# Delta rule: the block inverse's upper levels as 32 and 64 wide tiles, a new order of work, an announced loop return, and row sums on VectorE

## The diff under test

The levels work on tiles of the array, one matmul for each unit and each 32 (or 64) wide block, at the block's own rows and columns; the mask is needed for level 4 alone, and the level's products are copied by VectorE (copy_product, copy_t) and ScalarE (copy_x). The loops of all engines announce their return branch. The squares of k and of the gated output are each one ScalarE operation, and VectorE sums their rows. The sums of q's squares move from bank 3 to bank 1. The orders of TensorE, VectorE, ScalarE and GpSimd change.

```diff
+        def rounds(engine, n):
+            return nc.Fori(0, n, engines=bass.OrderedEngineSet([engine.engine]), hint_back_edge=True)
...
                 def square_z(s):
                     act.wait_ge(z_ready.sem, z_ready.after(s))
-                    act.wait_ge(f_steps.sem, f_steps.before(s))
-                    for u in range(U):
-                        last = nc.scalar.activation(Zsq[:, u, :], Z[:, u, :], ACT.Square, accum_out=ssz[:, u:u + 1])
-                    last.then_inc(z_squared.sem, 1)
+                    act.wait_ge(z_summed.sem, z_summed.before(s))
+                    nc.scalar.activation(Zsq[:], Z[:], ACT.Square).then_inc(z_squared.sem, 1)
...
+                def sum_z(s):
+                    dve.wait_ge(z_squared.sem, z_squared.after(s))
+                    dve.wait_ge(f_steps.sem, f_steps.before(s))
+                    nc.vector.tensor_reduce(ssz[:], Zsq[:], AX.X, ALU.add).then_inc(z_summed.sem, 1)
...
+                def copy_product(s, l):
+                    dve.wait_ge(at_ready.sem, at_ready.step(s, l - FIRST + 1))
+                    if l == 4:
+                        ins = nc.vector.tensor_tensor(Lv[:], bank[2][:, 0:P].rearrange("p (u n) -> p u n", u=U),
+                                                      mask32[:].rearrange("p (a n) -> p a n", a=1).broadcast_to([P, U, 32]), ALU.mult)
+                    elif l == 5:
+                        ins = nc.vector.tensor_copy(W5[:], bank[3][:, 0:P].rearrange("p (u n) -> p u n", u=U))
+                    else:
+                        ins = nc.vector.tensor_copy(W6[64:P], bank[2][64:P, 0:U * 64].rearrange("p (u n) -> p u n", u=U))
+                    ins.then_inc(masked.sem, 1)
+
+                def copy_t(s, l):
+                    dve.wait_ge(tx_ready.sem, tx_ready.step(s, l - FIRST + 1))
+                    if l == 4:
+                        for r, at in ((0, 0), (32, 32), (64, 0)):
+                            last = nc.vector.tensor_copy(T6[r:r + 32, :, at:at + 32],
+                                                         bank[3][r:r + 32, 2 * P:3 * P].rearrange("p (u n) -> p u n", u=U))
+                    else:
+                        last = nc.vector.tensor_copy(T6[32:64, :, 0:32], bank[3][32:64, P:2 * P].rearrange("p (u n) -> p u n", u=U))
+                    last.then_inc(t_copied.sem, 1)
...
                         weigh_y(s, c)
+                        sum_o(s)
+                        sum_k(s)
+                        copy_norms(s)
                         update_state(s)
-                        sum_o(s)
-                        copy_norms(s)
+                        copy_product(s, 4)
                         gate_o(s)
-                        mask_level(s, 4)
+                        copy_t(s, 4)
                         convolve(s, 1)
+                        sum_z(s)
                         scale_v(s, c)
+                        copy_product(s, 5)
                         convolve(s, 2)
-                        mask_level(s, 5)
+                        copy_t(s, 5)
+                        copy_product(s, 6)
                         make_am(s, c)
                         convolve(s, 3)
-                        mask_level(s, 6)
                         convolve(s, 4)
                         add_out(s, c)
...
+                def tile(dst, at, n, lhs, rhs, k, m):
+                    for u in range(U):
+                        last = nc.tensor.matmul(dst[m:m + lhs.shape[-1], at + u * n:at + (u + 1) * n], lhs[:, u], rhs[:, u],
+                                                start=True, stop=True, tile_position=(k, m))
+                    return last
...
+                        for r in range(0, P, 32):
+                            last = tile(bank[2], 0, 32, A[r:r + 32, :, r:r + 32], T[r:r + 32, :, r:r + 32], r, r)
+                    elif l == 5:
+                        pe.wait_ge(t_copied.sem, t_copied.step(s, 1))
+                        settled()
+                        for r in (0, 64):
+                            last = tile(bank[3], 0, 32, A[r:r + 32, :, r + 32:r + 64], T6[r:r + 32, :, 0:32], r, r + 32)
+                    else:
+                        pe.wait_ge(t_copied.sem, t_copied.step(s, 2))
+                        pe.wait_ge(x_copied.sem, x_copied.step(s, 1))
+                        settled()
+                        last = tile(bank[2], 0, 64, A[0:64, :, 64:P], T6[0:64], 0, 64)
+                    last.then_inc(at_ready.sem, 1)
...
+                    if l == 4:
+                        for r in (0, 32, 64):
+                            tile(bank[3], 2 * P, 32, x[r:r + 32, :, r:r + 32], Lv[r:r + 32], r, r)
+                        for r in range(0, P, 32):
+                            last = tile(bank[2], 2 * P, 32, Lv[r:r + 32], x[r:r + 32, :, r:r + 32], r, r)
+                    elif l == 5:
+                        tile(bank[3], P, 32, x[32:64, :, 32:64], W5[32:64], 32, 32)
+                        for r in (0, 64):
+                            last = tile(bank[3], P, 32, W5[r + 32:r + 64], x[r + 32:r + 64, :, r + 32:r + 64], r + 32, r)
+                    else:
+                        last = tile(bank[2], 0, 64, W6[64:P], x[64:P, :, 64:P], 64, 0)
+                    last.then_inc(tx_ready.sem, 1)
...
-                with pe.Fori(0, HP) as q:
+                with rounds(pe, HP) as q:
                     for c in range(NC):
                         s = q * NC + c
                         next_W = 48 * (q + 2) if c == NC - 2 else None
                         meet_state(s, c, s)
                         project(s, c, 0, next_W)
+                        turn_k(s, c)
                         solve(s, c)
                         project_gate(s, c, s, 32 * (q + 2) if c == 2 else None)
                         outputs_of_y(s, c)
-                        turn_k(s, c)
+                        sum_squares(s)
                         state_of_y(s, c)
-                        sum_squares(s)
+                        multiply_at(s, c, 4)
                         project(s, c, 1, next_W)
-                        multiply_at(s, c, 4)
+                        multiply_tx(s, c, 4)
                         sum_decays(s, c, q + 1 if c == NC - 1 else q)
                         turn_v(s)
-                        multiply_tx(s, c, 4)
                         project(s, c, 2, next_W)
+                        multiply_at(s, c, 5)
                         multiply_kq(s, c)
-                        multiply_at(s, c, 5)
+                        multiply_tx(s, c, 5)
                         project(s, c, 3, next_W)
-                        multiply_tx(s, c, 5)
-                        turn_z(s, exp_ready.after(s))
                         multiply_at(s, c, 6)
                         project(s, c, 4, next_W)
+                        turn_z(s, exp_ready.after(s))
+                        project(s, c, 5, next_W)
+                        multiply_tx(s, c, 6)
                         output(s, 16 * (q + 2) if c == 2 else None)
-                        multiply_tx(s, c, 6)
-                        project(s, c, 5, next_W)
```

More of the change, by code:

```diff
@@ L270, in delta_rule @@
         rq = sb("rq", [P, RING, U])
-        Lv = sb("Lv", [P, SOLVED, U, P])
+        Lv = sb("Lv", [P, U, 32])
+        T6 = sb("T6", [P, U, 64])
+        W5 = sb("W5", [P, U, 32])
+        W6 = sb("W6", [P, U, 64])
+        mask32 = sb("mask32", [P, 32])
         S = sb("S", [P, U, P])
@@ L327, in _ @@
                     nc.gpsimd.memset(t[:, 2:RING], 0.0)
-                for t in (S, vecB, Acc, Tm, vecB_all):
+                for t in (S, vecB, Acc, Tm, T6, vecB_all):
                     ins = nc.gpsimd.memset(t[:], 0.0)
                 ins.then_inc(rows_cleared, 1)
-                for l in range(SOLVED):
-                    nc.gpsimd.tensor_copy(Lv[:, l, :, :], ident[:].rearrange("p (a n) -> p a n", a=1).broadcast_to([P, U, P]))
             @block.tensor
@@ L388, in _ @@
                 nc.vector.memset(Sel[:, H:H + 2, :], 0.0)
+                lm = level_mask[:].rearrange("p (m n) -> p m n", n=BLK)
+                for m in range(1, 4):
+                    a, o = (lm[:, 0], ident[:, BLK:2 * BLK]) if m == 1 else (mask32[:, 0:BLK], mask32[:, BLK:32])
+                    if m > 1:
+                        dve.wait_ge(mask_steps, 2 * (m - 1))
+                    nc.vector.tensor_tensor(mask32[:, 0:BLK], a, lm[:, m], ALU.add).then_inc(mask_steps, 1)
+                    nc.vector.tensor_tensor(mask32[:, BLK:32], o, ident[:, 32 * m + BLK:32 * m + 32], ALU.add).then_inc(mask_steps, 1)
                 dve.wait_ge(ab_ready, 1)
@@ L533, in delta_rule @@
         x_in = per_slot("x_in", 32, 0)
[L534 to L537, removed]
+        at_ready = per_slot("at_ready", SOLVED, 0)
+        masked = per_slot("masked", SOLVED, 0)
+        tx_ready = per_slot("tx_ready", SOLVED, 0)
+        x_copied = per_slot("x_copied", 3, 0)
+        t_copied = per_slot("t_copied", 2, 0)
         Wg_in = sem("Wg_in")
@@ L644, in inverse_from_memory @@
```

(131 more changed lines are left out.)

21 lines of the change are left out of this document (11 added, 10 removed).

## What the kernel has to compute

```python
def step(S, inp):
    qt, kt, vt, gt, bt = inp
    S = S * jnp.exp(gt)[..., None, None]
    v_old = jnp.einsum('bhk,bhkv->bhv', kt, S)
    delta = (vt - v_old) * bt[..., None]
    S = S + jnp.einsum('bhk,bhv->bhkv', kt, delta)
    ot = jnp.einsum('bhk,bhkv->bhv', qt, S)
    return (S, ot)
...
o = o * jax.nn.silu(gate)
o = o * jax.lax.rsqrt(jnp.mean(o * o, axis=-1, keepdims=True) + EPS) * o_norm_w
o = o.reshape(b, t, VAL_DIM) @ W_o
```

## Baseline

| what | value |
|---|---|
| median of three runs | 3133.55 us (3131.15 to 3133.93) |
| profiled execution | 3131.31 us, span 3129.1 us |
| TensorE busy over the span | 2743.3 us (88%), 16071 matmul records |
| VectorE, ScalarE, GpSimd busy | 1800.6 us, 1457.5 us, 1021.4 us |
| 400 to 1600 us of the span (loop): TensorE, VectorE, ScalarE, GpSimd | 1167.74, 794.20, 798.61, 662.78 us of 1200 |
| granted TensorE clock in that stretch | 0.99 |
| one slot, from one state product (799.95 us) to the next (824.72 us) | 24.77 us |
| in it, TensorE's six stretches of levels 4 to 6 | 0.84, 1.73, 0.84, 1.73, 0.84, 0.84 us |

### One profiled run, no edit

The page is one execution under the profiler, slowest core; times in us unless marked ns, Lnnn a source line. Parts: engine busy times, 40 slices in busy tenths (PEclk is TensorE's granted clock), DMA queues, the critical chain, the costliest instruction groups (busy, mean ns, idle before and its releaser), DMA issues. The chain is left out here.

```text
span 3129.1 us, 56290 instructions
## 1 busy us (share of the span) xinstructions
PE 2743.3 (88%) x16071; PEld 2121.3 (68%) x16071; DVE 1800.6 (58%) x4601; ACT 1457.5 (47%) x4052; POOL 1021.4 (33%) x3016
## 2 busy tenths in 40 slices
PE   3999999999999999999999759683999963799995
PEld 3798998998989989989899635441333322455553
DVE  3666666666667666667676341354665656434335
ACT  1676666666666667666666411032545531011110
POOL 2455554555555555555555220100000002000001
PEclk7999999999999999999999879895999986899998
DMA  1111111111111111111111010102222303000000
GB/s 47 39 43 47 42 43 39 42 46 43 35 47 42 46 37 42 46 43 36 47 43 39 16 42 0 37 0 31 38 42 47 51 12 103 1 0 0 0 0 27
DMA packets 253715, 108.20 MB, mean 35 GB/s; under 512 B 119392, under 2 KB 245728, under 8 KB 253376
## 3 DMA queue, kind: packets, MB, share of 16 engines
q1 hardware_dynamic: 253376, 104.30, 14.3%
HBM read 63.68 MB, written 23.59 MB: 28 GB/s over the span
## 5 line engine op out<-in xcount | busy, mean ns | idle before, releaser
L964 DVE SCALAR_TENSOR_TENSOR dr_conv<-PS,dr_cw,dr_conv 128x256 f32<-128x256 f32 x1185 | 571.8, 483 | 316.7 <-ACT dr_conv L818 288.5
L1097 PE MATMUL PS<-Xc,dr_Wp 128*128 128x262 f32 x1584 | 441.4, 401 | 24.3 <-DMA dr_cw<-in_conv_w 19.7
L818 ACT ACTIVATE dr_conv<-PS,dr_cw 128x256 f32<-128x256 f32 x395 | 191.5, 485 | 289.6 <-PE PS L1097 265.5
L1980 PE MATMUL PS<-XT,ex_W 128*128 x640 | 289.9, 597 | 30.7 <-PEq L1967 30.7
L1097 PEld LDWEIGHTS PS<-Xc,dr_Wp 128*128 128x128 f32 x1584 | 275.3, 194 | 54.9 <-DMA dr_cw<-in_conv_w 21.3
L1230 PE MATMUL PS<-dr_Xm,dr_Lv 128*128 128x64 f32 x1560 | 268.0, 274 | 0.0
L196 POOL TENSOR_TENSOR n_rstd<-n_rstd,half 128x16 f32<-128x16 f32 x4 | 11.6, 2896 | 779.5 <-DVE n_rstd L165 779.5
L1774 DVE TENSOR_REDUCE at_mx<-PS 128x1 f32<-128x128 f32 (+7 forms) x256 | 180.7, 751 | 123.9 <-PE PS L1649 123.9
L726 POOL TENSOR_TENSOR dr_Db<-dr_Db,dr_Dm 32x14 f32<-32x14 f32 (+6 forms) x896 | 228.4, 255 | 70.6
L1755 ACT ACTIVATE at_PT<-PS 128x512 f32<-128x512 f32 (+3 forms) x384 | 169.9, 488 | 170.9 <-PE PS L1676 133.0
L722 POOL TENSOR_TENSOR dr_Dm<-dr_Db 32x14 f32<-32x14 f32 (+6 forms) x896 | 224.6, 251 | 60.1
(11 more groups left out here) (233 smaller groups left out, 5773.4 us busy)
## 6 DMA issues: line engine op xcount, KB each, us to landing
dr_am<-dr_AM SPq DMA_DIRECT2D x64, 256.0 KB, 2.3
dr_Tm<-dr_t SPq DMA_DIRECT2D x64, 256.0 KB, 2.9
dr_Xm<-dr_x SPq DMA_DIRECT2D x64, 256.0 KB, 3.5
dr_Wp<-in_L_W_qkv SPq DMA_DIRECT2D x96, 64.0 KB, 1.9
at_qs<-at_QP SPq DMA_DIRECT2D x96, 64.0 KB
at_ks<-at_QP SPq DMA_DIRECT2D x96, 64.0 KB
ex_W<-in_w SPq DMA_DIRECT2D x1, 2560.0 KB, 15.6
dr_Wg<-in_L_W_ab SPq DMA_DIRECT2D x18, 128.0 KB, 3.4
```

What stands on the lines that cost most here:

```text
L818: nc.scalar.activation(conv[:, kind, hh::2, :], bank[i % 2][:, 0:B * CW].rearrange("p (b n) -> p b n", b=B)[:, :, 0:P], ACT.Copy, scale=cw ...
L964: ins = nc.vector.scalar_tensor_tensor(out, src[:, :, j:j + P], cw[:, hh, kind, j:j + 1], out, ALU.mult, ALU.add)
L1097: last = nc.tensor.matmul(bank[i % 2][:, 0:B * CW].rearrange("p (b n) -> p b n", b=B), Wp[:, k, kind, hh, :], Xc[:, (c + 2) % NC, k, :, :] ...
L1980: last = nc.tensor.matmul(bk[:], w[:, k, e, :], XT[:, k, ds(n * 4 * P, 4 * P)], start=(k == 0), stop=(k == KD - 1))
```

## A guess before measuring

TensorE was taken to bound the delta rule, with slots of 24.77 us. Slots of 24.2 us save 36 us over 65 and the returns 28 us, giving 3070 us (2985 to 3165).

## Measured

New time over old: 1.0313, so slower.

The changed kernel takes 3230.41 us (median of 4 runs, 3228.74 to 3232.58), against 3132.35 us before: a ratio of 1.0313, 95% interval 1.0295 to 1.0331. It is 98 us slower.

A forecast was written before the change was run, and what follows sets the result against it.

The forecast's parts named there:

- The returns: At the loop's return, announcing the branch removes most of TensorE's about 4.3 us in "issue"; seven returns give back about 28 us.
- The tiles: In the levels, 144 tile records need 4.5 to 5.3 us instead of 6.82; TensorE alone saves 1.5 to 2.3 us per slot.
- The forecast's way to a slower kernel: Tile records take 40 ns or more, answers come later, VectorE's chain makes a slot 25.7 us; with the returns 3165 us.
- the sum for the new order: Sixth projection waits for fourth convolution, behind decay products and level 6's copy: slot 24 to 25 us, taken as 24.2.
- The row sums moved to VectorE: On VectorE, they cost about 0.65 us each on the same chain to the sixth projection.
- ScalarE's relief: Moving the row sums to VectorE relieves ScalarE, which is off the path; no size given.

## Afterwards

### Why the prediction was wrong

The forecast was a gain of some 62 us, to 3070 us; the kernel became 98 us slower, 3230 us.

The main cause: in the new order TensorE's sixth projection of a slot comes too early. It waits 1.80 us in every slot for VectorE's fourth convolution, which stands behind the copy of level 6's product (copy_product) and the decay products (make_am), and behind this wait TensorE's clock falls in most slots: in the slot from 1188.04 us the granted clock behind the wait was 0.67, and the output took 3.2 us instead of 1.8. Moving that one projection behind the output took the kernel from 3230 to 3096.7 us, and doing the convolution ahead of the copy of level 6's product and of the decay products took it to 3111.7 us. With seven matmuls that nobody needs in the place of the wait the clock stayed at full, and the kernel took 3153.6 us.

The accounts of the 98 us, from runs and slots, where "at full clock" is a slot whose granted clock was 1.00:

| part | us | from |
|---|---|---|
| announced return | -39 | the kernel before with it alone: 3093.4 us |
| slot at full clock, 25.58 instead of 24.77 us, over 65 slots | +53 | windows and starts of slots |
| lower clock behind the wait, 27.08 on the mean instead of 25.58 us, over 65 slots | +98 | starts of slots; with the wait filled by other matmuls 77 us came back, net of other waits |
| sum | +112 | measured: +98 |

The rest of 14 us is about what the late weights cost before and not after: in the kernel before with the announced return, one slot of each round is 1.0 to 1.6 us longer for them and another up to 0.6, and in the changed kernel TensorE comes to them later and finds them there. With the idle time filled by matmuls these waits came back (0.8 to 2.0 us, in up to two slots of each round), which goes with 77 and not 98 us being regained.

Point by point:

- The returns were forecast to give 28 us, most of seven gaps of about 4.3 us. The announcement alone gave 38.7 us: the slot behind each gap had also run at a lower clock (26.2 to 27.6 us instead of 24.77 in the trace of before), and this price of idle time was not in the forecast.
- The tiles were forecast at 28 to 33 ns a record, twice that at level 6, 4.5 to 5.3 us per slot instead of 6.82. The sum held: the first product of level 4 took 0.82 us for 32 records, 26 ns each, level 6 some 75 ns a record (above the forecast's 56 to 66), and the six stretches (0.82, 1.36, 0.52, 0.67, 0.61 and 0.60 us) together 4.6 us. What was not in it: the whole-array matmuls beside the tiles took longer than before, which takes back some 0.8 us of the 2.2. The forecast's way to a slower kernel, records of 40 ns or more and by them a slot of 25.7 us, did not happen; that the slot at full clock came out near that figure is chance, for it came there by another way.
- The step that failed is the sum for the new order. The forecast saw that the sixth projection now waits for the fourth convolution, and this for the decay products and level 6's product, followed this chain "to a slot of 24 to 25 us", and took 24.2. It is the right chain, mis-sized: the slot measured 25.58 us even at full clock. In the slot from 974.95 us, level 6's tile product is done after 18.36 us; its copy, the decay products and the convolution take 3.71 us; the projection (1.08), the last tile product (0.60) and the output (1.83) follow. In the 3.71 us TensorE has 1.9 us of work and waits for the other 1.80. The forecast priced the decay products (1.65 us), the convolution (1.51) and the last two (2.2) about right; it gave no time at which level 6's product is there.
- Missing altogether, and so put at nothing, was the price of idle time in clock: 1.5 us per slot on the mean, more than the 0.81 us by which the slot is longer at full clock. The trace of before shows this price: behind the long gap of a round's return the next state product took 3.3 us (929.27 to 932.57) instead of 1.8:

```profile
929.27 3.46 PE L1114 MATMUL PS<-dr_S,dr_QK 128*128 128x128 f32 x16 [4.21 <-issue]
```

- The row sums moved to VectorE were put on the same chain at 0.65 us each. The size was right (0.68 us), the place was not, for the gated output's sum: with it back on ScalarE the kernel took 3234.95 us, no less. VectorE waited 1.10 us behind it for TensorE anyway. That ScalarE's relief is off the path held.

What stays open: in four slots in a row (949 to 1052 us) the changed kernel kept its clock at 1.00 with the same wait of 1.80 us (25.58 to 25.59 us for three of them, 25.95 for the fourth), and no run shows why the clock fell in most others and not there. No run has this wait without tiles around it, so whether they take part in the fall is not shown; with no tiles in the kernel the clock fell behind the return's gap of 4.21 us. The tiles were not tried in the old order.

### What to carry to other kernels

When one engine is full from end to end, a new order is judged by each wait that it puts on that engine: add up the producer's chain from the last thing that it needs, and put it against the work that the full engine has meanwhile (here 3.7 us against 1.9). Idle time on TensorE can cost more than its length, because the matmuls behind it may run at half clock: here a wait of 1.80 us in each slot did so in most slots, while waits of 0.78 to 1.75 us, once or twice in eight slots, did not when the rest was filled. So a late operand is best met with other work, even if that only means moving one block of matmuls a few lines down (134 us here). And when such a wait is removed, look at what the faster engine runs into next: here it was the loads of the next weights, which stand behind the store of the decay products in the same queue: with the projection moved TensorE waited up to 3.5 us for them, with the convolution moved up to 5.2.

### What the runs showed of the hardware

A tile of 32x32 in float32, with weights of its own, goes at 26 ns per record (32 records in 0.82 us), where a 128x128 weight with 64 columns took 107 ns (64 records in 6.82 us). Part of what the tiles save is lost beside them. TensorE's timeline of a slot of the changed kernel at full clock:

```profile
984.28 1.15 PE L1137 MATMUL PS<-Xc,dr_Wp 128*128 128x262 f32 x4
985.36 0.65 PE L1248 MATMUL PS<-dr_Lv,dr_Xm 32*32 32x32 f32 x21
...
989.03 1.99 PE L1195 MATMUL PS<-dr_QK 128*128 128x256 f32 x8
990.95 0.34 PE L1248 MATMUL PS<-dr_W,dr_Xm 32*32 32x32 f32 x5
```

A projection between tiles takes 1.08 us from start to start (984.28 to 985.36), where it took 0.94 to 0.97 before the change; the product of k and q takes 1.92 us (989.03 to 990.95) instead of 1.73. With four projections, this product and the output that is about 0.8 us in a slot. The Trainium skill's page "TensorEngine Tiling (Array Packing)", section "Key Properties", says that changing the tiling mode drains TensorE. The trace agrees, with 0.1 to 0.2 us more for each such block.

Idle time of 1.80 us on TensorE lowered the granted clock from 2.4 to 1.2 GHz for a part of what followed in most slots, though TensorE had worked without a gap over 0.2 us for 19 us before; seven useless matmuls in its place made the kernel 77 us faster. In that kernel the granted clock stayed at 1.00 from 270 to 1779 us over twelve waits of 0.78 to 1.75 us for weights, and in the changed kernel it stayed there in four slots with the wait of 1.80 us.

The return of the long loop cost TensorE 4.1 to 4.7 us of "issue" each time and the slot behind it 1.4 to 2.8 us at a lower clock; announcing the branch on all engines took both away, 38.7 us for seven returns.
